# In each half of a tile-step, TensorE makes the position items ahead of the weighing

### Which function is being tuned?

```python
x = x + 0.5 * ffn(layernorm(x))            # 8 experts, top 2, rank 16
x = x + attention(layernorm(x))
x = x + 0.5 * ffn(layernorm(x))

# attention: B=2, L=2048, H=16 heads of d=16, float32
AC = einsum('bhid,bhjd->bhij', q + u_bias, k)            # content scores
BD = rel_shift(einsum('bhid,hjd->bhij', q + v_bias, rp)) # position scores
attn = softmax((AC + BD) * scale, axis=-1)
out = einsum('bhij,bhjd->bhid', attn, v)
```

### What was edited?

The block that makes the position items of a half moves from behind the two calls of `weigh` to the place ahead of them. Both stay behind the two calls of `turn` and ahead of `content` and `fold`. No instruction, wait or buffer is added or taken away, and the other engines' programs are the same.

```diff
                         if there(step, k):
                             turn(step, k, 2 * h)
                             turn(step, k, 2 * h + 1)
+                        if there(step, n):
+                            for m in made_at(k, h):
+                                positions(step, n // FT, m)
                         weighs = k - 1 + h
                         if there(step, weighs):
                             weigh(step, weighs, 2 - 2 * h)
                             weigh(step, weighs, 3 - 2 * h)
-                        if there(step, n):
-                            for m in made_at(k, h):
-                                positions(step, n // FT, m)
                         if there(step, k + AC_AHEAD + h):
                             content(step, k + AC_AHEAD + h, 1 - h)
                         if h and k % FT == 1 and group_there(step, fold_no(k)):
                             fold(step, k)
```

### What does the profiler show before the change?

How to read it: one execution, slowest core, us unless ns; L and a number is a source line. 1 busy time by engine, 2 the same in 40 slices (tenths; PEclk the granted TensorE clock), 3 DMA queues, 4 the chain that set the end, 5 groups by cost and what they waited for, 6 DMA issues and landing times. The chain is left out here.

```text
span 3071.8 us, 110086 instructions
## 1 busy us (share of the span) xinstructions
PE 2890.8 (94%) x40768; PEld 2032.9 (66%) x40768; DVE 2637.6 (86%) x5042; ACT 2502.2 (81%) x3854; POOL 2316.7 (75%) x4135
## 2 busy tenths in 40 slices
PE   7775899999999999989999999999999999999966
PEld 4551577776776777667767767776776677777646
DVE  6770799998988999979989989988998999999977
ACT  4555788888988888879888888988898889889832
POOL 5555888888887887778888888888788888888820
PEclk9885899999999999999999999999999999999987
DMA  6557788888888888878888888888888888888751
GB/s 225 163 184 176 210 225 224 233 225 228 226 221 223 223 231 222 223 191 229 230 227 223 227 226 219 231 227 226 220 231 216 224 226 233 225 223 228 209 153 56
DMA packets 290292, 657.40 MB, mean 214 GB/s; under 512 B 189536, under 2 KB 256992, under 8 KB 272352
## 3 DMA queue, kind: packets, MB, share of 16 engines
q0 software_dynamic: 190960, 526.89, 65.2%
q1 hardware_dynamic: 98800, 123.38, 13.8%
HBM read 77.19 MB, written 46.14 MB: 40 GB/s over the span
## 5 line engine op out<-in xcount | busy, mean ns | idle before, releaser
L857 POOL DMA_DIRECT2D score<-score x3999 | 2186.2, 550 | 501.7 <-ACT score L1116 432.5
L1114 ACT COPY score<-pos_bank 128x512 f32<-128x512 f32 x2048 | 1104.7, 597 | 284.2 <-PE pos_bank L990 282.3
L1124 ACT ACTIVATE score<-score,low 128x1024 f32<-128x1024 f32 x1024 | 1197.2, 1170 | 36.6 <-DVE low L1177 30.7
L1186 DVE COPY prob_t<-pt_bank 128x512 f32<-128x512 f32 x1792 | 1161.6, 684 | 8.1 <-PE pt_bank L1056 7.9
L1056 PEld LDWEIGHTS pt_bank<-ident_sb,score 128*128 128x128 f32 x8192 | 952.3, 142 | 219.4 <-issue 48.2
L1056 PE MATMUL pt_bank<-ident_sb,score 128*128 128x128 f32 x8192 | 1084.1, 275 | 10.8 <-ACT score L1124 7.6
L1177 DVE CUSTOM_DVE_ANT_0 score<-ac_bank,score 128x1024 f32<-128x1024 f32 x512 | 627.0, 1225 | 250.2 <-PE ac_bank L1042 129.4
L1177 DVE CUSTOM_DVE_ANT_0 score<-ac_bank,score,low 128x1024 f32<-128x1024 f32 x512 | 657.2, 1284 | 61.4 <-PE ac_bank L1042 53.4
L990 PE MATMUL pos_bank<-pos,qv 96*32 96x512 bf16 (+15 forms) x12160 | 661.8, 317 | 30.1 <-DMA qv<-qv_parts 24.5
L1070 PE MATMUL acc_bank<-prob_t,vs 128*32 128x128 f32 x16384 | 664.9, 279 | 5.2 <-issue 5.1
L1042 PE MATMUL ac_bank<-ks,qu 96*128 96x512 bf16 x2048 | 624.0, 386 | 35.3 <-DVE low L1177 33.7
(11 more groups left out here) (94 smaller groups left out, 857.4 us busy)
## 6 DMA issues: line engine op xcount, KB each, us to landing
score<-score POOLq DMA_DIRECT2D x3937, 129.5 KB, 5.1
pos<-pos_parts SPq DMA_DIRECT2D x96, 128.0 KB, 8.4
qv<-qv_parts SPq DMA_DIRECT2D x192, 64.0 KB, 7.2
ks<-k_parts SPq DMA_DIRECT2D x192, 64.0 KB, 7.2
qu<-qu_parts SPq DMA_DIRECT2D x192, 64.0 KB, 7.0
v_heads<-v_sb SPq DMA_DIRECT2D x8, 1024.0 KB, 6.0
vs<-v_heads SPq DMA_DIRECT2D x32, 256.0 KB, 7.7
pos_parts<-part SPq DMA_DIRECT2D x16, 384.0 KB, 2.7
```

The costliest lines, as they stand in the source:

```text
L857: pool.dma_start(shifted(odd, s, groups, 0), shifted(odd, s, groups, QUAD - 1 - s))\
L1114: act.copy(score[:, at + f, c * BANK:(c + 1) * BANK], ring(m)[:, :]).then_inc(pos_out, 1)
L1124: act.activation(cols, cols, ACT.Exp, bias=low[:, slot(k), NH - 1:NH], scale=-1.0)\
L1186: dve.tensor_copy(prob_t[:, c, :], PT[c % 2][:, :]).then_inc(copied, 1)
```

### How fast was the old version?

| what | value |
|---|---|
| time, median of 3 (lowest to highest) | 3069.74 us (3067.54 to 3080.58) |
| the profiled execution's own time / its span | 3073.7 us / 3071.8 us |
| busy over the span: TensorE, VectorE, ScalarE, GpSimd | 2890.8, 2637.6, 2502.2, 2316.7 us |
| busy in the 600 us from 1600 to 2200 us | TensorE 595.33, VectorE 543.19, ScalarE 533.77, GpSimd 491.46 us |
| granted TensorE clock in that stretch | 1.00 |
| DMA share and rate in that stretch | 0.85, 225 GB/s |

### What did the forecast say?

TensorE was taken to set the pace, busy 595 of 600 us, its sum unchanged. Later moves were to add 5 to 8 us, earlier position items perhaps giving a few back: 3074 us, range 3045 to 3105.

### What happened to the run time?

Change in run time: -0.37%.

| | kernel before | kernel after |
|---|---|---|
| median (lowest to highest), 12 runs each | 3070.64 us (3066.09 to 3080.58) | 3059.36 us (3052.69 to 3073.88) |
| ratio, 95% interval | | 0.9963 [0.9947, 0.9979] |
| profiled execution's time / span | 3073.7 / 3071.8 us | 3058.44 / 3056.6 us |
| busy from 1600 to 2200 us: TensorE, VectorE, ScalarE, GpSimd | 595.33, 543.19, 533.77, 491.46 us | 596.53, 544.62, 530.16, 492.14 us |
| granted TensorE clock in that stretch | 1.00 | 1.00 |

The kernel got faster by about 11 us (0.4%). "Issue" marks idle time in which the engine waited for nothing that the profile shows. The granted clock is 1.00, the 2.4 GHz level, in both traces from 330 to 2900 us, so the clock does not explain the difference.

A forecast was written before the change was run, and what follows sets the result against it.

The forecast's parts named there:

- TensorE's own sum stays as it is: TensorE, attention loop: swapping two neighbours of about 0.5 us each leaves its half of about 2.42 us unchanged.
- ScalarE's earlier position banks are mostly idle time off the path: ScalarE gets position banks about 0.47 us earlier; of its 200.4 us wait, most gain is off the path.
- The later weighing delays the copy of the sums and with it the moves: ScalarE's sums copy, each of 128 groups: GpSimd's moves start up to 0.5 us later, 5 to 8 us more.
- the few us of gain that it allowed: Earlier position items in the other halves may give a few us back.
- The feared case: Nearly every group loses most of 0.5 us, ScalarE also delaying position banks: 128 times 0.35 us, about 3115 us.

The follow-up runs named there:

- the second trace: A second trace of the same changed kernel, with no further edit; in it VectorE waited 77.6 us, 58 times, for the moves.

### Why was the prediction wrong?

**The measured outcome and its main cause.** The kernel went from 3070.64 to 3059.36 us, because TensorE, which paces the attention loop, passes an undisturbed half of a tile-step in 2.400 us instead of 2.423 us. Right behind the full-width transposes the weights of the next kind are not loaded ahead: in all halves of both traces, whichever kind came next, the first load started at most 2 ns ahead of the first matmul, after 0.17 us of idle loading where nothing else held it up. For the weighing (fp32, 128 columns per matmul) this goes with a first step of 133 ns; behind position items, with the load 0.21 us ahead, it is 113 ns. A position item (bf16, 512 columns) loses less there: its first step grows from 220 to 227 ns. Whether the length or the type makes it less sensitive was not separated. The steps into the second kind and into content are together some 9 ns shorter besides, and no run says why. That makes 23 ns in an undisturbed half. By the medians of the eight halves of a group it is 105 ns per group, 13 us over the loop, against 11 us measured.

What isolates it: with items and weighings alternating one by one, the same number of changes of kind in both runs, the half took 2.427 us with the weighing first (3069.88 us, ratio 0.9999) and 2.403 us with the item first (3065.49 us, ratio 0.9973). The traces show the half cleanly; in the times the two differ by only 4 to 8 us. The Trainium skill, page "TensorEngine Tiling (Array Packing)", section "Key Properties", says that changing the tiling mode drains TensorE. The traces fit that: from full-width transposes to 32-column work the load started at most 2 ns ahead, and from 32-column work to the full-width content at most 5 ns, before and after the change, while between the two 32-column kinds it mostly started 0.1 to 0.2 us ahead.

**"TensorE's own sum stays as it is": the step that failed.** The prediction argued that two neighbours of about 0.5 us, both writing 32-column tiles between full-width work, can change places for free. The switches between tile shapes are indeed the same in number. But the two kinds don't bear the first one equally well, and the trace of the kernel before already shows the idle 0.17 us in front of the weighing's weight load. The prediction treated the order of equal work on one engine as neutral and gave no term to it. That term was minus 13 us, larger than the loss of 5 to 8 us that it did count. (The 1.02 us from transposes to weighing, which it took as part of a half of 2.42 us, belong to the first half of a group, which has a median of 2.47 us; in most halves that step is 0.97 us.)

**"ScalarE's earlier position banks are mostly idle time off the path": borne out.** ScalarE waited 253.6 us for them before and 145.9 us after (330 to 2900 us). With ScalarE made to wait for the weighing, 232.5 us in total, the kernel kept its ratio, 0.9962 [0.9945, 0.9979]; a share of up to some 5 us is not excluded.

**"The later weighing delays the copy of the sums and with it the moves": seen in the trace; its price was not settled.** Against TensorE's schedule the sums left 0.46 us later and the moves started 0.34 us later. The prediction priced this at 5 to 8 us. With the old order kept only in the half that finishes the sums, one of eight, the moves went back to their old place and the kernel took 3046.55 us (ratio 0.9917 [0.9897, 0.9938]) against 3059.36 and, repeated, 3058.28 us of the full change (ratio 0.9963 both times). So in the full change the swap in that one half costs 12 to 14 us. With that half alone swapped the kernel did not move (3071.27 us, ratio 1.0000 [0.9985, 1.0016]); its own saving is 3 us, so the loss there is about 2 us, give or take 5. The two parts gain 25 and 1 us by themselves and 11 us together, so the price depends on the order in the other halves. Of the 25 us, TensorE's shorter halves explain 13; the rest is less waiting than in the kernel before, and where it comes from was not found. One reading, not tested: a shorter loop has less margin for moves whose own length stays at 17 to 18 us per group.

**The forecast.** 3074 us was on the wrong side of 3070.64 us, as every term with a number in it was a loss; the few us of gain that it allowed were put down to earlier position items and not to TensorE. The feared case, nearly every group losing 0.35 us, did not come: the waits of VectorE for moves rose from 31 to 47 times (58 in the second trace), not to all 128 groups. That the measured time still lay between 3045 and 3105 us was not for the reasons given.

Open: the run with alternating items, item first, has nearly the undisturbed half of the changed kernel (2.403 us) and a time 6 us above it. The two intervals overlap, and the execution that was traced was its slowest (3076.85 us), so the cause was not followed.

### What carries over to other kernels?

When one engine paces a loop, the order of equal work on it can have a price of its own. Compare start-to-start steps, first of undisturbed rounds and then place by place in the pattern: busy time did not show the saving here, and the undisturbed rounds alone promised over 20 us where 11 us came. Behind a switch of tile shape on TensorE it paid here to put the bf16 work of 512 columns per matmul first and the fp32 work of 128 columns behind it; try the order for other shapes. Before moving work later on the pacing engine, look for the one round in which another engine waits for its end; leaving just that round alone gave the better kernel here, 3046.55 us.

### What did the hardware show that was not expected?

- The same eight matmuls of the weighing take 243 ns to the next kind behind the transposes and 222 ns behind a position item. The difference is in their first step, 133 against 112 ns.
- Changes between the bf16 items (96x32 weights) and the fp32 weighing (128x32 weights) are nearly free in an undisturbed half: two more per half cost 3 ns.
- At every switch between 32-column and full-width work in the traces before and after, in both directions, the weight load started at most 5 ns ahead of its matmul.
- A saving of 1% in a half (23 of 2,423 ns) shows clearly in the medians of a trace, although the times of one kernel scatter by 10 us and more.
